# Attention in front of two mixtures of experts: later raw loads, the transposed q moved, high and low weight parts dealt out anew

## The chip, the cores and the metric

The kernel runs on one Trainium2 chip, on 8 cores at once. Each core has its own image of the batch (128 channels by 256 pixels) and does all the work for it, so the cores share nothing but the memory behind their DMAs. The time is the device time of the slowest core, in microseconds.

## The reference, cut to what matters

```python
x = x + conv(_ln_c(x), ...)                 # deformable attention, per image
t = _to_tokens(x)                           # 256 tokens of 128
t = t + ffn0(_ln_t(t), ...)                 # 8 experts, top 2, hidden 512
x = _from_tokens(t, x)
x = x + channel_mix(_ln_c(x), alpha, beta)  # softmax over channels
t = _to_tokens(x)
t = t + ffn1(_ln_t(t), ...)                 # 8 experts again
x = _from_tokens(t, x)

# conv: 8 heads of 16, a grid of 4 x 4 positions
q = einsum('oc,bchw->bohw', w_q, x)
t = gelu(oi[:, :, ::4, ::4] * w_off1 + b_off1)       # oi is q by groups
off = tanh(einsum('oc,bchw->bohw', w_off2, t)) * 4
kv_feats = grid_sample_bilinear(oi, grid + off)
k, v = split(einsum('oc,bchw->bohw', w_kv, kv_feats))
attn = softmax(einsum('bhid,bhjd->bhij', q * scale, k))
out = einsum('oc,bchw->bohw', w_out, attn @ v) + b_out

# an expert: every token goes through every expert, weighted by comb
h = gelu(x_flat @ w1[e].T + b1[e]);  out = out + comb[:, e:e+1] * (h @ w2[e].T + b2[e])
```

## The kernel before

The stages follow each other: attention, experts(0), channels (the channel mix), experts(1). Each engine has its own program written out by hand in these stages, and the engines meet at named semaphores; nothing is reordered by a scheduler.

The expert products are done in three passes, to be nearly as exact as float32: every weight is split into a rounded high part wh and a low part wl = raw - wh, and the activations likewise into xh, xl and hh, hl. A layer has 8 experts, an expert two pieces (W1 and W2, 128x512 each), so there are 32 pieces. The raw weights arrive by SyncE's DMAs in a ring of six slots (raw), an expert in each; a slot is loaded again when both low pieces of its old expert are done. High parts come in two ways: of experts 0 to 4 ScalarE rounds raw to wh (weights_hi, ten pieces), of the others GpSimd issues DMAs that cast on the way (its own weights_hi). Seven low pieces are VectorE's (LO_DVE), the others GpSimd's (weights_lo). The tables HI_PIECES, LO_PIECES and POOL_LO say how many pieces an engine does at which point of its program.

In attention x is loaded twice, as tokens (xt_in) and by channels (x_c). VectorE makes the statistics (bn_stats, bn_aggr, var), GpSimd the root (rstd, from var), VectorE the normalised tokens xn, TensorE their transpose. Then: q at 16 sampled pixels, gelu (tg), the offsets by a matmul over tm, tanh (th), distances (dist), the samples' weights smp, the sampled features (kvf_mm, masked in msk, summed to kvf), k and v (kbd, vbd), the scores, the softmax, its transpose attT, and the projection onto x1t, which already holds x. Then statistics, the second rstd, xn again and experts(0). The function root(m) is GpSimd's: root(1) is the second rstd.

TensorE's clock is kept up by matmuls of zeros into an unused bank: keep_clock(n) issues n of them, each 128x512 in bf16, and the table KEEP says how many at which place. ScalarE's functions need tables, which load_table fetches (Gelu and Tanh together, then Exp for the softmax, then Gelu again).

```python
def weights_lo(count):
    for i in [next(pieces) for _ in range(count)]:
        pool.wait_ge(*loaded(i // 2))
        pool.wait_ge(*rounded(i))
        tt(w_rows(wl, i), raw_rows(i), w_rows(wh, i).bitcast(F32), ALU.subtract)
```

## Time and profile before

| | us |
|---|---|
| median of 3 runs | 96.05 (95.58 to 96.38) |
| the profiled execution | 95.85 |
| its span on the slowest core (core 5) | 94.1 |
| spans of all cores | 91.2 to 94.1 |
| TensorE matmul busy in core 5 | 82.3 (88%) |
| VectorE, ScalarE, GpSimd busy | 61.2, 59.3, 49.8 |

The span runs from the first to the last instruction of a core; the time of the execution is 1.75 us longer. The profile is one execution, and an engine's share of busy time is a mean over stages that have different limits. The matmuls of zeros count as busy TensorE time.

### The profile page before, as it was taken

What the parts mean: (1) busy time and instruction counts of PE and PEld (TensorE: products, weight loads), DVE (VectorE), ACT (ScalarE), POOL (GpSimd) and SP (SyncE); (2) the same over time, 40 slices, a digit from 0 to 9 for tenths busy, and PEclk for the clock granted to TensorE, in tenths of its full rate; (3) what the DMA queues carried; (4) which work ended last, traced back from release to release, by engine and by line L of the source; (5) the groups of instructions that cost most, each with busy time, mean ns of one, the idle gap of its engine ahead of it and who ended that gap; (6) DMA issues with size and microseconds to landing.
All of it is one profiled execution on the core that took longest, in us unless ns stands there. A gap on an engine that the chain in (4) does not pass through costs nothing.

```text
span 94.1 us, 1701 instructions; the slowest of 8 cores (91.2 to 94.1 us)
## 1 busy us (share of the span) xinstructions
PE 82.3 (88%) x560; PEld 67.4 (72%) x560; DVE 61.2 (65%) x170; ACT 59.3 (63%) x139; POOL 49.8 (53%) x58
## 2 busy tenths in 40 slices
PE   6919974698999999999999799589999999999960
PEld 2316631675379998999999744236997999999950
DVE  0152267866539762749997767555678759989790
ACT  2303399369349869999799303522997699697900
POOL 1030132910692769999999257188006989633300
PEclk9996699759999999999999999999999999999997
DMA  0989999999999999769892502400000000000001
GB/s 9 207 218 313 307 314 312 317 291 300 314 287 312 347 343 310 204 209 312 272 359 54 200 0 54 169 7 0 0 0 0 3 0 0 7 0 0 0 0 56
DMA packets 4616, 15.06 MB, mean 160 GB/s; under 512 B 512, under 2 KB 1152, under 8 KB 4608
## 3 DMA queue, kind: packets, MB, share of 16 engines
q1 hardware_dynamic: 2736, 8.78, 30.3%
q0 software_dynamic: 1584, 5.77, 19.8%
q10 hardware_dynamic: 288, 0.41, 2.1%
q8 instruction: 4, 0.07, 0.3%
q14 instruction: 4, 0.03, 0.3%
HBM read 14.83 MB, written 0.13 MB: 159 GB/s over the span
## 4 chain that ended last, share of the span: by engine, by line
PE 39%; POOL 22%; issue 17%; DVE 9%; ACT 6%; DMA 4%; POOLq 0%; DVEq 0%; ACTq 0%
POOL wl L886 16%; PE pY L424 5%; PE pY L426 4%; PE pY L425 4%; DMA xt_in<-in_xt 4%; PE pH L424 4%; PE pH L425 4%; PE pH L426 4%; POOL acc L912 3%; PE pH L315 3%; DVE wl L660 3%; POOL rstd L896 2%; ACT wh L540 2%; ACT L533 1%; DVE xn L677 1%
## 5 line engine op out<-in xcount | busy, mean ns | idle before, releaser
L886 POOL TENSOR_TENSOR wl<-raw,wh 128x512 fp32r<-128x512 f32 x25 | 31.6, 1284 | 8.5 <-DVE comb L824 5.9
L603 ACT ACTIVATE pH<-pH,par 128x256 f32<-128x256 f32 x60 | 24.1, 453 | 3.4 <-PE pH L458 2.1
L836 DVE TENSOR_TENSOR hl<-pH,hh 128x512 fp32r<-128x512 f32 x30 | 20.4, 690 | 8.0 <-ACT hh L612 4.4
L315 PE MATMUL pH<-idle 128*128 128x512 bf16 x65 | 18.8, 423 | 0.9 <-DVE idle L866 0.9
L424 PE MATMUL pY<-hh,wh 128*128 128x256 f32 x64 | 18.7, 291 | 0.2 <-DVE hl L836 0.2
L426 PE MATMUL pY<-hl,wh 128*128 128x256 f32 x64 | 17.8, 279 | 0.0
L425 PE MATMUL pY<-hh,wl 128*128 128x256 f32 x64 | 17.8, 279 | 0.0
L424 PE MATMUL pH<-xh,wh 128*128 128x256 f32 x56 | 16.0, 285 | 0.0
L426 PE MATMUL pH<-xl,wh 128*128 128x256 f32 x56 | 15.8, 283 | 0.0
L425 PE MATMUL pH<-xh,wl 128*128 128x256 f32 x56 | 15.8, 282 | 0.0
L612 ACT ACTIVATE hh<-pH 128x512 fp32r<-128x512 f32 x20 | 12.0, 600 | 1.7
L315 PEld LDWEIGHTS pH<-idle 128*128 128x128 bf16 x65 | 7.3, 116 | 7.9 <-issue 3.1
L424 PEld LDWEIGHTS pY<-hh,wh 128*128 128x128 f32 x64 | 12.1, 189 | 0.8 <-issue 0.8
L425 PEld LDWEIGHTS pY<-hh,wl 128*128 128x128 f32 x64 | 12.1, 189 | 0.0
L426 PEld LDWEIGHTS pY<-hl,wh 128*128 128x128 f32 x64 | 12.0, 188 | 0.0
L424 PEld LDWEIGHTS pH<-xh,wh 128*128 128x128 f32 x56 | 10.6, 190 | 0.0
L426 PEld LDWEIGHTS pH<-xl,wh 128*128 128x128 f32 x56 | 10.6, 189 | 0.0
L425 PEld LDWEIGHTS pH<-xh,wl 128*128 128x128 f32 x56 | 10.6, 189 | 0.0
L891 POOL DMA_DIRECT2D wh<-in_weights x11 | 6.2, 574 | 8.0 <-DMA raw<-in_weights 5.5
L912 POOL TENSOR_TENSOR acc<-acc,prod 128x256 f32<-128x256 f32 x10 | 7.4, 740 | 5.5 <-DVE prod L845 5.4
L896 POOL TENSOR_TENSOR rstd<-var,half 128x2 f32<-128x2 f32 x4 | 2.8, 708 | 12.7 <-DVE var L672 7.7
L845 DVE SCALAR_TENSOR_TENSOR prod<-pY,par,cb 128x256 f32<-128x256 f32 x16 | 7.6, 477 | 0.8 <-ACT cb L597 0.7
(205 smaller groups left out, 122.3 us busy)
## 6 DMA issues: line engine op xcount, KB each, us to landing
raw<-in_weights SPq DMA_DIRECT2D x16, 512.0 KB, 7.3
wh<-in_weights POOLq DMA_DIRECT2D x11, 512.0 KB, 6.9
par<-in_params ACTq DMA_DIRECT2D x1, 249.5 KB, 7.6
...
xt_in<-in_xt SPq DMA_DIRECT2D x1, 128.0 KB, 3.6
x_c<-in_x SPq DMA_DIRECT2D x1, 128.0 KB, 7.5
out<-x_moe SPq DMA_DIRECT2D x1, 128.0 KB, 1.7
```

The lines of the kernel that those rows point to most:

```text
L315: mm(pH[1][:], idle[:].to_broadcast([P, P]), idle[:].to_broadcast([P, 4 * P]), start=True, stop=True)
L424: mm(bank, hi, mh, start=first, stop=False)
L425: mm(bank, lo, mh, start=False, stop=False)
L426: return mm(bank, hi, ml, start=False, stop=last)
L603: last = fn(one, one, ACT.Gelu, bias=col(f"b1_{n}")[:, t:t + 1])
L612: fn(ring(hh, K), unit_bank(u), ACT.Copy).then_inc(hi_act, 1)
L836: tt(ring(hl, K), unit, ring(hh, K).bitcast(F32), ALU.subtract).then_inc(lo_done, 1)
L845: stt(prod[:, e % 2], pY[e % 2][:, 0:PIX], col(f"b2_{n}")[:, e:e + 1], cb[:, e], ALU.add, ALU.mult)\
L886: tt(w_rows(wl, i), raw_rows(i), w_rows(wh, i).bitcast(F32), ALU.subtract).then_inc(w_lo["pool"], 1)
L891: nc.gpsimd.dma_start(flat(wh[e // E][:, e % E]), weights_in[e // E, e % E])\
L896: tt(rstd[:], var[:], half[:], ALU.pow).then_inc(root_done, 1)
L912: tt(acc[:], (resid[n] if e == 0 else acc)[:], prod[:, e % 2], ALU.add).then_inc(acc_done, 1)
```

## The change

- SyncE waits until xt_in has landed before it issues the first raw load; ScalarE does the same with the second piece of the parameters, and its first table load comes ahead of that.
- The two matmuls for q transposed (qT) stand behind the offsets matmul, and their copy moves from VectorE to ScalarE, behind the distances.
- ScalarE does two high parts ahead of the Exp table load and four behind it, instead of six behind it; the one between vo and exp goes to the end, where there are four instead of three.
- VectorE has five low pieces instead of seven. It does one instead of two behind smp, none in the softmax, none after it, and one behind the first residual. GpSimd gets pieces 2 and 3, to be done when vbd is there, between its cast DMAs and its second rstd.
- The copy of the second half of attT moves from ScalarE to VectorE.
- Each bn_aggr follows its bn_stats directly, with a wait for it.
- Matmuls of zeros: 12 for 10 at the start, 7 for 9 behind the offsets, 1 new behind k and v, 7 for 6 in the softmax.

GpSimd, from the first rstd to the second and behind it. First the kernel before (wh<-in_weights is a cast DMA, w_in2 the landing of raw 2, var_done the statistics):

```order
L896 TENSOR_TENSOR rstd<-var,half 128x2 [waits var_done,pool_const]
L920 TENSOR_TENSOR xb<-x_c,par 128x256 [waits par_in,first_in,x_in]
L891 DMA wh<-in_weights 128x1024 [waits w_in2]
L891 DMA wh<-in_weights 128x1024 [waits w_in3]
L891 DMA wh<-in_weights 128x1024 [waits w_in4]
L891 DMA wh<-in_weights 128x1024 x4
L896 TENSOR_TENSOR rstd<-var,half 128x2 [waits var_done]
L886 TENSOR_TENSOR wl<-raw,wh 128x512 [waits w_hi,w_in2]
L886 TENSOR_TENSOR wl<-raw,wh 128x512 [waits w_hi,w_in3] x2
```

And the changed kernel, the same place:

```order
L898 TENSOR_TENSOR rstd<-var,half 128x2 [waits var_done,pool_const]
L922 TENSOR_TENSOR xb<-x_c,par 128x256 [waits par_in,first_in,x_in]
L893 DMA wh<-in_weights 128x1024 [waits w_in2]
L893 DMA wh<-in_weights 128x1024 [waits w_in3]
L893 DMA wh<-in_weights 128x1024 [waits w_in4]
L893 DMA wh<-in_weights 128x1024 x4
L888 TENSOR_TENSOR wl<-raw,wh 128x512 [waits w_hi,w_in1,vbd_done]
L888 TENSOR_TENSOR wl<-raw,wh 128x512 [waits w_hi,w_in1]
L898 TENSOR_TENSOR rstd<-var,half 128x2 [waits var_done]
L888 TENSOR_TENSOR wl<-raw,wh 128x512 [waits w_hi,w_in2]
```

Two low pieces, behind a wait for vbd, now stand between the cast DMAs and the rstd of root(1).

ScalarE, from the tanh to the copy of vo. Before (w_in0 is the landing of raw 0):

```order
L554 ACTIVATE th<-pA 128x256 [waits off_mm]
L559 ACTIVATE dist<-th,par 128x8x4 [waits th_done]
L559 ACTIVATE dist<-th,par 128x8x4 x3
L533 ACT_TABLE_LOAD
L533 ACTIVATE table_load<-half 128x1
L540 ACTIVATE wh<-raw 128x512 [waits w_in0] x2
L540 ACTIVATE wh<-raw 128x512 [waits w_in1] x2
L540 ACTIVATE wh<-raw 128x512 [waits w_in2] x2
L565 ACTIVATE vo<-pY 128x128 [waits vo_mm]
```

And now:

```order
L557 ACTIVATE th<-pA 128x256 [waits off_mm]
L562 ACTIVATE dist<-th,par 128x8x4 [waits th_done]
L562 ACTIVATE dist<-th,par 128x8x4 x3
L566 ACTIVATE qT<-pY 128x256 [waits qT_mm]
L543 ACTIVATE wh<-raw 128x512 [waits w_in0] x2
L536 ACT_TABLE_LOAD
L536 ACTIVATE table_load<-half 128x1
L543 ACTIVATE wh<-raw 128x512 [waits w_in1] x2
L543 ACTIVATE wh<-raw 128x512 [waits w_in2] x2
L571 ACTIVATE vo<-pY 128x128 [waits vo_mm]
```

The copy of qT and the two high parts of raw 0 moved ahead of the table load.

VectorE, from the offsets product to kvf. Before:

```order
L690 TENSOR_TENSOR tm<-tg,off_mask 128x256 [waits tg_done,dve_step]
L693 COPY qT<-pY 128x256 [waits qT_mm]
L695 TENSOR_SCALAR att_mask<-par 128x8
L699 SCALAR_TENSOR_TENSOR dist<-th,par 128x128 [waits th_done]
L699 SCALAR_TENSOR_TENSOR dist<-th,par 128x128
L703 SCALAR_TENSOR_TENSOR dist<-dist 128x256 [waits dve_step]
L706 TENSOR_SCALAR dist<-dist 128x384 [waits dist_done,dve_step]
L707 TENSOR_TENSOR smp<-dist 128x256 [waits dve_step]
L660 TENSOR_TENSOR wl<-raw,wh 128x512 [waits w_hi,w_in0] x2
L711 TENSOR_TENSOR msk<-pH,par 128x128 [waits kvf_mm]
L714 TENSOR_REDUCE kvf<-msk 128x16 [waits msk_done]
```

And now:

```order
L694 TENSOR_TENSOR tm<-tg,off_mask 128x256 [waits tg_done,dve_step]
L696 TENSOR_SCALAR att_mask<-par 128x8
L700 SCALAR_TENSOR_TENSOR dist<-th,par 128x128 [waits th_done]
L700 SCALAR_TENSOR_TENSOR dist<-th,par 128x128
L704 SCALAR_TENSOR_TENSOR dist<-dist 128x256 [waits dve_step]
L707 TENSOR_SCALAR dist<-dist 128x384 [waits dist_done,dve_step]
L708 TENSOR_TENSOR smp<-dist 128x256 [waits dve_step]
L665 TENSOR_TENSOR wl<-raw,wh 128x512 [waits w_hi,w_in0]
L712 TENSOR_TENSOR msk<-pH,par 128x128 [waits kvf_mm]
L715 TENSOR_REDUCE kvf<-msk 128x16 [waits msk_done]
L665 TENSOR_TENSOR wl<-raw,wh 128x512 [waits w_hi,w_in0]
```

The copy of qT is gone, and of the two low pieces between smp and msk one is left; the other follows kvf.

The diff, without the renamed semaphores:

```diff
 
 PIECES = 4 * E
-LO_DVE = (0, 1, 2, 3, 4, 24, 25)
+LO_DVE = (0, 1, 4, 24, 25)
 CAST_FROM = 5
...
 
 
-HI_PIECES = dict(samples=6, exp=1, x1t=3)
-LO_PIECES = dict(samples=2, kv=1, softmax=1, x1t=1, outer=2)
+HI_PIECES = dict(dist=2, samples=4, x1t=4)
+LO_PIECES = dict(samples=1, kv=1, resid=1, outer=2)
 POOL_CASTS_PACED = (2, 3, 4)
 POOL_CASTS_LATE = 4
-POOL_LO = dict(norm1=3, norm2=2, chexp=1, norm3=2)
+POOL_LO = dict(softmax=2, norm1=3, norm2=2, chexp=1, norm3=2)
 POOL_LO_WINDOW = ((2, 2, 2, 2, 1, 2), (2, 2, 2, 0, 0, 0))
 POOL_CASTS_WINDOW = ((1, 1, 1, 1, 0, 0), (0, 0, 0, 0, 0, 0))
 
-KEEP = dict(start=10, offsets=9, samples=4, softmax=6, norm=7, input=2, max=3, deT=2, outer=4, first=1, q=1)
+KEEP = dict(start=12, offsets=7, samples=4, kv=1, softmax=7, norm=7, input=2, max=3, deT=2, outer=4, first=1, q=1)
 LEAD = 4
...
         def _(sp):
             sp.dma_start(xt_in[:], xt).then_inc(xt_in_done, 16)
+            sp.wait_ge(xt_in_done, 16)
             for e in range(2 * E):
...
                 pe.wait_ge(xn_c_done, 1)
                 mm(pC[:, 0:PIX], col("wq"), xn_c[:], start=True, stop=True).then_inc(q_mm, 1)
-                for t in range(TT):
-                    last = mm(tile(pY[0], t), tile(xn_c, t), col("wq"), start=True, stop=True)
-                last.then_inc(qT_mm, 1)
 
...
                 mm(pA[:, 0:2 * GP], ones[:].to_broadcast([P, P]), tm[:].rearrange("p a g s -> p (a g s)"),
                    start=True, stop=True).then_inc(off_mm, 1)
+                for t in range(TT):
+                    last = mm(tile(pY[0], t), tile(xn_c, t), col("wq"), start=True, stop=True)
+                last.then_inc(qT_mm, 1)
 
...
                 mm(pA[:, POS:2 * POS], col("wv"), kvf[:], start=True, stop=True).then_inc(kv_mm, 1)
 
+                keep_clock(KEEP["kv"])
+
                 pe.wait_ge(q_sb, 1)
...
                 pe.wait_ge(vo_sb, 1)
                 for t in range(TT):
-                    pe.wait_ge(attT_sb, t + 1)
+                    pe.wait_ge((attT0_sb, attT1_sb)[t], 1)
                     mm(x1t[t], tile(attT, t), vo[:], start=False, stop=True).then_inc(x1t_mm, 1)
...
                               scale=OFFSET_SCALE * PIX_SCALE)
                 last.then_inc(dist_done, 1)
+                act.wait_ge(qT_mm, 1)
+                fn(qT[:], pY[0][:, 0:PIX], ACT.Copy).then_inc(qT_done, 1)
+                weights_hi(HI_PIECES["dist"])
                 load_table(ACT.Exp)
...
                 act.wait_ge(vo_mm, 1)
                 fn(vo[:], pY[0][:, 0:P], ACT.Copy).then_inc(vo_sb, 1)
-                weights_hi(HI_PIECES["exp"])
                 for t in range(TT):
...
                     fn(part, part, ACT.Exp).then_inc(exp_done, 1)
                 load_table(ACT.Gelu)
-                for t in range(TT):
-                    act.wait_ge(attT_mm, t + 1)
-                    fn(tile(attT, t), (pA, pH[0])[t][:, 0:P], ACT.Copy).then_inc(attT_sb, 1)
+                act.wait_ge(attT_mm, 1)
+                fn(tile(attT, 0), pA[:, 0:P], ACT.Copy).then_inc(attT0_sb, 1)
                 weights_hi(HI_PIECES["x1t"])
...
 
             act.dma_start(par[:, 0:FIRST_PARAMS], params[:, 0:FIRST_PARAMS]).then_inc(first_in, 16)
-            act.dma_start(par[:, FIRST_PARAMS:NCOL], params[:, FIRST_PARAMS:NCOL]).then_inc(par_in, 16)
             act.wait_ge(pool_const, 1)
             load_table(ACT.Gelu)
+            act.wait_ge(xt_in_done, 16)
+            act.dma_start(par[:, FIRST_PARAMS:NCOL], params[:, FIRST_PARAMS:NCOL]).then_inc(par_in, 16)
             act.wait_ge(first_in, 16)
...
                         dve.wait_ge(tok_mm[m - 1], t + 1)
                     nc.vector.bn_stats(bns[:, t], src[t]).then_inc(stats_done, 1)
-                dve.wait_ge(stats_done, (m + 1) * TT)
-                for t in range(TT):
+                    dve.wait_ge(stats_done, m * TT + t + 1)
                     last = nc.vector.bn_aggr(mv[:, t], bns[:, t])
...
                 tt(tm[:], spread(spread(tg[:], 1, HEADS), 1, 2), spread(off_mask[:], 3, POS), ALU.mult)\
                     .then_inc(tm_done, 1)
-                dve.wait_ge(qT_mm, 1)
-                nc.vector.tensor_copy(qT[:], pY[0][:, 0:PIX]).then_inc(qT_done, 1)
-
                 ts(att_mask[:], group, ATT_SCALE, None, ALU.mult)
...
                 tt(kbd[:], spread(pA[:, 0:POS], 1, HEADS), spread(att_mask[:], 2, POS), ALU.mult).then_inc(kbd_done, 1)
                 tt(vbd[:], spread(pA[:, POS:2 * POS], 1, HEADS), spread(group, 2, POS), ALU.mult).then_inc(vbd_done, 1)
-                weights_lo(LO_PIECES["softmax"])
 
...
                 for t in range(TT):
                     tt(heads(att, t), heads(att, t), spread(heads(rs, t), 2, POS), ALU.mult).then_inc(att_done, 1)
-                weights_lo(LO_PIECES["x1t"])
+                dve.wait_ge(attT_mm, 2)
+                nc.vector.tensor_copy(tile(attT, 1), pH[0][:, 0:P]).then_inc(attT1_sb, 1)
 
...
                     dve.wait_ge(x1c_mm, 1)
                     tt(resid[0][:], pC[:, 0:PIX], xb[:], ALU.add).then_inc(resid_done, 1)
+                    weights_lo(LO_PIECES["resid"])
                 else:
...
                 weights_hi(1)
             weights_hi(POOL_CASTS_LATE)
+            pool.wait_ge(vbd_done, 1)
+            weights_lo(POOL_LO["softmax"])
             root(1)
...
```

## Rows read from the trace of the kernel before

**Rows 1.** Spans and granted TensorE clocks of three cores.

```profile
core 1: 91.2 us, clock 0.994
core 2: 92.5 us, clock 0.975
core 5: 94.1 us, clock 0.958
```

**Rows 2.** Busy time, core 5: width, PE, PEld, DVE, ACT, POOL, clock, DMA, GB/s.

```profile
25.00:53.00 28.00, 27.15 (x220) 25.75 (x218) 20.00 (x49) 22.78 (x53) 24.06 (x25) 1.00 0.88 276
```

**Rows 3.** GpSimd: start, us, what, [idle before, us, releaser]; last row core 2, others core 5.

```profile
16.62 2.64 POOL L891 DMA_DIRECT2D wh<-in_weights  x5 [1.57 <-DMA raw<-in_weights]
24.29 0.72 POOL L896 TENSOR_TENSOR rstd<-var,half 128x2 f32<-128x2 f32 x1 [5.02 <-ACT wh L540]
31.77 2.55 POOL L886 TENSOR_TENSOR wl<-raw,wh 128x512 fp32r<-128x512 f32 x2
22.71 0.72 POOL L896 TENSOR_TENSOR rstd<-var,half 128x2 f32<-128x2 f32 x1 [4.31 <-ACT wh L540]
```

**Rows 4.** TensorE, core 5, in order of time.

```profile
0.93 3.91 PE L315 MATMUL pH<-idle 128*128 128x512 bf16 x10 [0.93 <-DVE idle L866]
...
6.75 0.50 PE L321 MATMUL pH<-par,xn 128*128 128x128 f32 x2 [1.91 <-DVE xn L677]
...
9.27 1.06 PE L337 MATMUL pY<-par,acc 128*128 128x128 f32 x4
10.12 1.02 PE L341 MATMUL pA<-tm,ones 128*128 128x256 f32 x2
...
13.64 0.68 PE L349 MATMUL pH<-smp,qT 128*128 128x128 f32 x4 [0.53 <-DVE smp L707]
...
16.75 0.37 PE L356 MATMUL pA<-kvf,par 128*128 128x16 f32 x2 [1.56 <-DVE kvf L714]
...
22.70 0.46 PE L381 MATMUL pB<-vo,attT 128*128 128x128 f32 x2 [0.35 <-ACT attT L574]
...
23.65 1.69 PE L315 MATMUL pH<-idle 128*128 128x512 bf16 x7
```

**Rows 5.** TensorE, core 1: the first transposes and the first projection.

```profile
6.30 0.49 PE L321 MATMUL pH<-par,xn 128*128 128x128 f32 x2 [1.16 <-DVE xn L677]
...
19.86 0.46 PE L381 MATMUL pB<-vo,attT 128*128 128x128 f32 x2 [0.30 <-ACT attT L574]
```

**Rows 6.** Two short stretches of core 5, columns as in rows 2.

```profile
7.60:7.80 0.20, 0.20 (x1) 0.20 (x2) 0.00 (x0) 0.20 (x1) 0.00 (x0) 0.50 0.77 245
11.00:11.20 0.20, 0.20 (x3) 0.08 (x1) 0.00 (x0) 0.02 (x1) 0.00 (x0) 1.00 0.85 348
```

**Rows 7.** DMA issues with KB and us to landing: core 5, last row core 6.

```profile
par<-in_params ACTq DMA_DIRECT2D x1, 249.5 KB, 7.6
xt_in<-in_xt SPq DMA_DIRECT2D x1, 128.0 KB, 3.6
xt_in<-in_xt SPq DMA_DIRECT2D x1, 128.0 KB, 2.7
```

**Rows 8.** Two stretches at the start of core 5, columns as in rows 2.

```profile
1.00:2.00 1.00, 1.00 (x3) 0.37 (x4) 0.00 (x0) 0.34 (x1) 0.00 (x0) 1.00 0.00 0
2.00:5.00 3.00, 2.84 (x8) 0.86 (x6) 0.57 (x3) 1.15 (x2) 0.00 (x0) 1.00 0.81 178
```

**Rows 9.** VectorE, core 5: smp to msk, and the second bn_stats pair.

```profile
13.07 0.43 DVE L707 TENSOR_TENSOR smp<-dist 128x256 f32<-128x256 f32 x1
14.71 1.29 DVE L660 TENSOR_TENSOR wl<-raw,wh 128x512 fp32r<-128x512 f32 x2 [1.21 <-ACT wh L540]
15.92 0.28 DVE L711 TENSOR_TENSOR msk<-pH,par 128x128 f32<-128x128 f32 x1
...
23.42 0.30 DVE L667 BATCH_NORM_STATS2 bns<-pH 128x6 f32<-128x128 f32 x1
```

**Rows 10.** The first raw load of core 5 alone.

```profile
DMA to landing us min/median/max: 7.4/7.4/7.4
```

More of the change, by code:

```diff
@@ L230, in metaformer @@
         exp_done, att_done, vo_mm, vo_sb = sem("exp_done"), sem("att_done"), sem("vo_mm"), sem("vo_sb")
-        attT_mm, attT_sb, xb_done, x1t_mm, x1c_mm = (sem("attT_mm"), sem("attT_sb"), sem("xb_done"), sem("x1t_mm"),
-                                                     sem("x1c_mm"))
+        attT_mm, attT0_sb, attT1_sb, xb_done = sem("attT_mm"), sem("attT0_sb"), sem("attT1_sb"), sem("xb_done")
+        x1t_mm, x1c_mm = sem("x1t_mm"), sem("x1c_mm")
         x2t_mm, xnc_mm, max_done, mean_done = sem("x2t_mm"), sem("xnc_mm"), sem("max_done"), sem("mean_done")
@@ L335, in attention @@
                 mm(pC[:, 0:PIX], col("wq"), xn_c[:], start=True, stop=True).then_inc(q_mm, 1)
+                pe.wait_ge(tm_done, 1)
+                mm(pA[:, 0:2 * GP], ones[:].to_broadcast([P, P]), tm[:].rearrange("p a g s -> p (a g s)"),
+                   start=True, stop=True).then_inc(off_mm, 1)
                 for t in range(TT):
@@ L338, in attention @@
                 last.then_inc(qT_mm, 1)
-                pe.wait_ge(tm_done, 1)
-                mm(pA[:, 0:2 * GP], ones[:].to_broadcast([P, P]), tm[:].rearrange("p a g s -> p (a g s)"),
-                   start=True, stop=True).then_inc(off_mm, 1)
                 keep_clock(KEEP["offsets"])
```

## The prediction

> **What bounds the kernel now.** I read the spans of the cores first [rows 1]: the slowest, core 5, takes 94.1 us, its neighbours 91 to 92.5. Core 5 also shows the lowest granted clock. Then the stretch of the first expert loop [rows 2]: TensorE works 27.15 of 28.00 us at full clock. The expert loops are TensorE's; attention, ahead of them, is a chain of waits, and that is where the change lies. So I split the span at one instruction that every core has: GpSimd's second rstd, which releases the normalised tokens that the first experts need. It starts at 24.29 us in core 5 and at 22.71 us in core 2 [rows 3]. 94.1 - 24.29 = 69.8 us, and 92.5 - 22.71 = 69.8 us: **what follows that rstd costs the same in both cores**, and the difference between cores is all made in attention. The question is when the second rstd starts in the changed kernel, and what TensorE's clock does behind it.
>
> Attention in core 5 is 2.4 us longer than in core 1, from the first transposes (6.75 and 6.30) to the first output projection (22.70 and 19.86): 15.95 against 13.56 us [rows 4, 5]. Of that, a stretch at half clock explains a part: TensorE idled 1.91 us before its transposes [rows 4], was at 0.50 at 7.6 us and back at 1.00 at 11.0 [rows 6]. Core 1 shows what attention takes with the clock mostly held.
>
> **The parts of the change.**
>
> Raw loads behind x. In core 5 the tokens (xt_in) take 3.6 us from issue to landing, in core 6 only 2.7 [rows 7]. With nothing else in flight but the first parameters, I take the good core's 2.7 for all: landing at 0.75 + 2.7 = 3.45 instead of 4.35 us, 0.9 us for core 5. The transposes would follow 2.4 us behind the landing as now (4.35 to 6.75), so at 5.85 us. TensorE must also get through its dummy matmuls: ten took 3.91 us from 0.93 [rows 4], two more at the mean of 0.39 end at 5.6 us. Both give about **5.9 us** with the 0.1 of the statistics below. The 1.91 us of idle time goes, and with it, I expect, the early fall of the clock.
>
> The price stands in the DMA rows. Nothing moves before 2.00 us, though the first issue is at 0.75; between 2.00 and 5.00 us 178 GB/s moved, 534 KB [rows 8]. 280 KB of them are xt_in and the first parameters; the other 254 KB are loads that now wait. Issued at 3.45, their first bytes flow 1.25 us later at 4.7 and some 60 KB move by 5.00. So the stream is late by at least 194 KB, 0.65 us at some 300 GB/s. At the most it is late by the shift of raw's first issue, 1.17 to 3.45, which is 2.3 us, less the 0.9 us that 280 KB ahead of it took: 1.4 us. I take **1.1 us, between 0.65 and 1.4**. The Trainium skill ("DMA: Bandwidth & Descriptors", section "Anatomy of one DMA — SWDGE (gpsimd) path") states a fixed cost of about 2.0 us per transfer beside the bytes, measured for GpSimd's queue; a wait on a landing puts this cost in series, and as an estimate by that page the stream would be 2 us late instead of 1.1, and the sum below 0.9 us higher. The second piece of the parameters waits in the same way on ScalarE; from issue to landing it takes 7.6 us [rows 7], so it is there at some 11 us, and the kv product, which needs it, comes at 13.5: covered.
>
> q transposed behind the offsets. In core 5 two matmuls (four records from 9.27) stand before the offsets matmul at 10.12 [rows 4]: 0.85 us at half clock. At full clock it would be half of that or nothing, since VectorE's product (tm) comes at nearly the same time. With the early clock held I count 0, at most 0.43. The copy of qT now stands on ScalarE behind the distances and is covered by VectorE's own steps up to smp.
>
> High parts ahead of the table load, one low piece instead of two. VectorE finished smp at 13.50 us, then waited 1.21 us for ScalarE's first wh, which stood behind the table load, and did two pieces in 1.29 us; only then came msk, at 15.92 [rows 9]. TensorE had delivered the sampled features at 13.64 + 0.68 = 14.3 [rows 4]. Now two wh stand ahead of the table load and one piece of 0.69 us is left: smp ends 13.50, wh is there at 13.6, the piece is issued through by 14.3, msk follows at 14.35. **1.57 us gained** on the path. It hangs on raw 0 having landed; issued at 1.17 it took 7.4 us [rows 10], so 8.6, and is due 1.1 us later at 9.7, when ScalarE, in the new timeline, comes to it at 10.5. If it were late by 1 us more, 0.2 us of the gain would go.
>
> In the softmax, two pieces leave VectorE (VectorE stood idle before mx with its piece there, so nothing), and the second attT copy moves to VectorE, beside ScalarE's. The first copy still waits for the table load: 0. The clock: TensorE idled 1.56 us before the kv product [rows 4], a gap that closes with msk. Core 1 held its clock through the softmax, so I take core 1's pace for all.
>
> Statistics: each bn_aggr now has a wait of its own and the second bn_stats stands behind the first. One bn_stats takes 0.30 us and its twin starts 0.22 behind it [rows 9]; the aggregate between them can push the second by a tenth or so, at most by 0.30. I take 0.12, four times, of which two (before the channel mix and before the second experts) lie on the path: **0.2 us**. Piece 4 behind the residual stands where VectorE waited for the gates' logits; 0, at most the piece's own 0.69 less that wait.
>
> Then attention would give: core 1's first projection at 19.86, less 6.30 - 5.9 = 0.4, less 1.57: 17.9 us. From there to the rstd core 5 took 22.70 to 24.29, 1.59 us; plus 0.12. **The second rstd could start at 19.6 us**, 4.7 us before core 5's.
>
> **But it stands behind two low pieces on GpSimd.** Five cast DMAs, each a busy instruction, begin when raw 4 has landed: 16.62 us, 2.64 us long [rows 3]. In the kernel before GpSimd then had 5 us of slack. Now raw 4 is 1.1 us late, and two pieces (2.55 us a pair [rows 3]) are queued before the rstd: 16.62 + 1.1 + 2.64 + 2.55 = **22.9 us**. The wait on vbd_done is long past by then (15 us). VectorE waits for rstd, and TensorE for VectorE. So the gain of attention, 4.7 us, is cut to 24.29 - 22.9 = 1.4 us.
>
> And TensorE stands idle meanwhile. Its seven dummy matmuls ended 2.64 us behind the projection (22.70 to 25.34), which puts their end at 20.5; its transposes follow the rstd by 1.2 us, at 24.1: 3.6 us of nothing. In core 5 an idle time of 1.91 us was followed by 3.4 us at half clock [rows 4, 6]. If the clock falls here, it falls into the first experts, where TensorE is the bound [rows 2]. Wholly inside the loop it costs half of 3.4, 1.7 us; if it falls while the engine still stands idle, little. I take **0.8, between 0 and 1.7**.
>
> **The sum**, against the profiled execution: 22.9 + 69.8 + 0.2 + 0.8 = 93.7 us of span, 0.4 under 94.1. The execution of 94.1 us of span took 95.85, so 95.45, say **95.5**. The median of the three runs is 96.05, 0.2 above the profiled one, which is inside their own spread (95.58 to 96.38).
>
> The Trainium skill ("GPSIMD Engine Reference", section "1. Specifications") says that GpSimd shares its SBUF interfaces with VectorE and contends with VectorE instructions that have two SBUF inputs. The pieces now run beside the softmax; a pair of now takes 2.55 us while VectorE works 20 of 28 us beside it [rows 2, 3], and no price by the page is in the sum.
>
> **The rivals.**
> A, the forecast: GpSimd late, part of a clock fall. 95.5, its own range 94.8 to 96.5. Chance 0.47.
> B, GpSimd late but the clock holds or falls unseen, and the stream is only 0.65 us late: 22.4 + 69.8 + 0.2 = 92.4 of span, 94.2 in time. For it: core 1 idled 1.16 us before its transposes [rows 5] and kept its clock, 0.994 over the whole span [rows 1]. Against: the gap here is three times that. Chance 0.2.
> C, GpSimd is not late: raw 4 lands earlier than I think, or casts are issued faster, and attention's gain comes through. At 19.6 the span is 89.6, the time 91.4. Against it: even with no delay of the stream, 16.62 + 5.19 = 21.8. Chance 0.08.
> D, slower: the clock falls as the expert loop begins, all 3.4 us of it in dense work, after an idle gap that the change makes. It decides from the gap TensorE has before its transposes; price 1.7, with the stream 1.4 us late: 23.2 + 69.8 + 0.2 + 1.7 = 94.9, 96.7 in time, and with the page's 2 us more it passes 97. Chance 0.15.
> E, the change doesn't do what it says: xt_in lands no earlier, as its packets are ahead of raw's anyway. Then TensorE's early idle time stays, but the rstd is GpSimd's all the same, so 95.5 again or 0.5 more. Chance 0.1.
>
> **How the numbers follow.** About 1% (1 us) is what a measurement of this kernel can tell from no change. Faster, under 95.1: B's 0.18, C's 0.08, a quarter of A's 0.47, and E's 0.02 make 0.40. Slower, over 97.0: half of D, and the ends of A and E, 0.15. Same: 0.45. The range leaves out C and half of B's end below and the top of D: 93.3 to 97.1.
>
> **What would show it.** First transposes near 5.9 us in all cores; msk within 0.1 us of the samples' matmul; GpSimd without idle time between its last cast and the second rstd, which starts at 22 to 23.4 us though var was there at 19.6; a gap of 3 us on TensorE before the second transposes, a granted clock of 0.5 for some 3 us near 24 us; raw 4's cast issue at 17 to 18 us. The prediction is wrong if the rstd waits for var again (then attention took all the gain, and the time is near 92), or if raw 4 lands as early as before.

## The result, and the profile after

| | before | after |
|---|---|---|
| median of 5 runs each, same chip, us | 96.05 (95.46 to 96.38) | 99.13 (99.07 to 100.27) |
| the profiled execution, us | 95.85 | 99.24 |
| span of the slowest core, us | 94.1 (core 5) | 97.4 (core 2) |
| spans of all cores, us | 91.2 to 94.1 | 92.7 to 97.4 |

The changed kernel is slower: 1.034 times the time before, 95% interval 1.027 to 1.041. I had forecast 95.5 us, and 99.1 lies outside the range of 93.3 to 97.1. Some executions of any of these kernels are several per cent longer at a lower clock; the medians are of all executions, the ratios and intervals leave those out. As with [rows 1], first the spans and clocks, here of the slowest core, of the fastest, and of core 5:

```profile
core 1: 92.7 us, clock 1.000
core 2: 97.4 us, clock 0.947
core 5: 94.7 us, clock 0.982
```

The page follows the chain of work that ended last back from the last instruction. Its shares of the span by engine, first before (core 5), then after (core 2):

```profile
PE 39%; POOL 22%; issue 17%; DVE 9%; ACT 6%; DMA 4%; POOLq 0%; DVEq 0%; ACTq 0%
PE 29%; POOL 26%; issue 19%; DMA 16%; DVE 4%; SPq 2%; ACT 0%; POOLq 0%; DVEq 0%
```

GpSimd's share, most of it low pieces, was large before and has grown a little, from 22 to 26%. What is new is the 16% of DMA, 14% of it raw loads: the chain now goes from GpSimd's casts back to a landing.

The slowest core in order of time (start, us, what, and in brackets the idle time before and its releaser), from the tokens' statistics to the first low piece behind the second rstd. These rows answer to [rows 3, 4, 9]:

```profile
3.33 0.29 DVE L672 BATCH_NORM_STATS2 bns<-xt_in 128x6 f32<-128x128 f32 x1 [2.43 <-DMA xt_in<-in_xt]
...
5.94 0.39 PE L322 MATMUL pH<-par,xn 128*128 128x128 f32 x2
...
11.23 0.68 DVE L665 TENSOR_TENSOR wl<-raw,wh 128x512 fp32r<-128x512 f32 x1
12.18 0.29 DVE L712 TENSOR_TENSOR msk<-pH,par 128x128 f32<-128x128 f32 x1 [0.26 <-PE pH L350]
...
18.91 1.69 PE L316 MATMUL pH<-idle 128*128 128x512 bf16 x7
19.40 0.17 DVE L676 TENSOR_SCALAR var<-mv 128x2 f32<-128x2 f32 x1
19.47 2.65 POOL L893 DMA_DIRECT2D wh<-in_weights  x5 [2.91 <-DMA raw<-in_weights]
22.10 2.52 POOL L888 TENSOR_TENSOR wl<-raw,wh 128x512 fp32r<-128x512 f32 x2
24.54 0.74 POOL L898 TENSOR_TENSOR rstd<-var,half 128x2 f32<-128x2 f32 x1
25.24 3.72 POOL L888 TENSOR_TENSOR wl<-raw,wh 128x512 fp32r<-128x512 f32 x3
25.32 0.41 DVE L681 TENSOR_SCALAR xn<-pB,mv,rstd 128x128 f32<-128x128 f32 x1 [5.75 <-POOL rstd L898]
...
25.79 0.79 PE L322 MATMUL pA<-par,xn 128*128 128x128 f32 x2 [5.19 <-DVE xn L681]
27.70 1.82 DVE L665 TENSOR_TENSOR wl<-raw,wh 128x512 fp32r<-128x512 f32 x1
...
29.82 0.17 DVE L782 COPY logit<-pB 128x16 f32<-128x16 f32 x1 [0.30 <-PE pB L429]
```

The reader is to see three things. Attention did get its gain: the first transposes at 5.94, msk no longer held by a second piece, var done at 19.57 where core 5 had needed over 24 us. Then GpSimd waits for raw 4 until 19.47, issues its casts, does its two pieces, and comes to the rstd at 24.54; VectorE and TensorE stand idle for over 5 us. And the last rows: a low piece (piece 4, behind the residual) that takes VectorE 0.68 us like the one at 11.23 takes 1.82 here, beside three pieces of GpSimd. In this core that delays nothing, since VectorE then waits 0.30 us for TensorE.

The clock in the same core, with the columns of [rows 2] (width; busy time and instructions of PE, PEld, DVE, ACT, POOL; clock; DMA share; GB/s):

```profile
21.00:22.80 1.80, 0.00 (x0) 0.00 (x0) 0.00 (x0) 0.00 (x0) 1.80 (x4) 1.00 1.08 296
22.80:33.00 10.20, 7.21 (x32) 6.49 (x33) 5.84 (x22) 3.66 (x9) 6.43 (x7) 0.50 1.06 313
33.00:36.00 3.00, 3.00 (x26) 3.00 (x26) 2.31 (x4) 1.76 (x5) 2.88 (x3) 0.98 0.99 343
```

TensorE idled from 20.60, and for 10.2 us the granted clock was 0.50 (1.2 GHz); 7.2 us of that were matmuls. Core 5 was back sooner: it had 20 matmul records in 4 us from 25.00 and 35 in the next four:

```profile
25.00:29.00 4.00, 4.00 (x20) 3.29 (x20) 2.85 (x7) 1.59 (x4) 2.98 (x3) 0.58 1.09 320
29.00:33.00 4.00, 4.00 (x35) 4.00 (x35) 3.41 (x17) 3.77 (x10) 1.39 (x2) 1.00 1.05 322
```

Core 1 kept full clock, and shows something else. GpSimd's two pieces run from 19.95 to 22.48, and VectorE's var, an instruction on 128x2 numbers that takes 0.17 us elsewhere, takes 3.16 and ends with them:

```profile
19.35 3.16 DVE L676 TENSOR_SCALAR var<-mv 128x2 f32<-128x2 f32 x1
19.95 2.53 POOL L888 TENSOR_TENSOR wl<-raw,wh 128x512 fp32r<-128x512 f32 x2
22.59 0.72 POOL L898 TENSOR_TENSOR rstd<-var,half 128x2 f32<-128x2 f32 x1
23.29 4.19 POOL L888 TENSOR_TENSOR wl<-raw,wh 128x512 fp32r<-128x512 f32 x3
...
23.81 0.65 PE L322 MATMUL pA<-par,xn 128*128 128x128 f32 x2 [3.27 <-DVE xn L681]
```

All eight cores by the split of the prediction, at the second rstd (the rest is span less rstd; gap is TensorE's idle time before the transposes behind it; half is the time at clock 0.50 behind the rstd's gap, from windows and mean clocks):

| core | third cast | var done | rstd | rest | gap | half |
|---|---|---|---|---|---|---|
| 0 | 18.04 | 19.89 | 23.11 | 73.1 | 3.44 | 6.8 |
| 1 | 17.33 | 22.51 | 22.59 | 70.1 | 3.27 | 0 |
| 2 | 19.47 | 19.57 | 24.54 | 72.9 | 5.19 | 10.2 |
| 3 | 16.94 | 22.12 | 22.20 | 73.0 | 2.67 | 6.8 |
| 4 | 18.20 | 19.55 | 23.26 | 72.9 | 3.93 | 6.8 |
| 5 | 18.50 | 20.07 | 23.56 | 71.1 | 3.84 | 3.4 |
| 6 | 18.08 | 19.97 | 23.14 | 71.1 | 3.39 | 3.4 |
| 7 | 17.23 | 22.41 | 22.49 | 73.0 | 2.81 | 6.8 |

Before, the third cast stood at 15.75 to 16.71, the rest was 69.7 to 69.8 and the gap 0.17 in every core. So the slowest span grew from 24.29 + 69.8 to 24.54 + 72.9: the rstd gave nothing back, and the rest grew by 0.3, which I put down to the statistics, and by some 2.8 behind the fall of the clock.

### The profile page after: what moved, and what is told of

Read it like the earlier page. It is cut to its first block, busy times and chain, and to the rows that moved or that the text cites. A ratio compares the mean times of both kernels' runs of the same rounds, so it can differ in the third digit from the quotient of the medians.

```text
span 97.4 us, 1705 instructions; the slowest of 8 cores (92.7 to 97.4 us)
## 1 busy us (share of the span) xinstructions
PE 83.6 (86%) x562; PEld 68.2 (70%) x562; DVE 61.7 (63%) x168; ACT 59.6 (61%) x139; POOL 52.2 (54%) x60
## 4 chain that ended last, share of the span: by engine, by line
PE 29%; POOL 26%; issue 19%; DMA 16%; DVE 4%; SPq 2%; ACT 0%; POOLq 0%; DVEq 0%
POOL wl L888 18%; DMA raw<-in_weights 14%; PE pY L427 4%; PE pY L429 4%; PE pY L428 4%; PE pH L427 4%; PE pH L429 3%; PE pH L428 3%; POOL acc L914 3%; DMA xt_in<-in_xt 3%; POOL wh L893 2%; POOL rstd L898 2%; SPq L303 2%; PE pB L503 1%; PE pA L503 1%
## 5 line engine op out<-in xcount | busy, mean ns | idle before, releaser
L888 POOL TENSOR_TENSOR wl<-raw,wh 128x512 fp32r<-128x512 f32 x27 | 34.1, 1286 | 8.5 <-DVE comb L826 5.9
L316 PE MATMUL pH<-idle 128*128 128x512 bf16 x67 | 19.9, 431 | 0.9 <-DVE idle L868 0.9
L427 PE MATMUL pH<-xh,wh 128*128 128x256 f32 x56 | 16.8, 300 | 0.0
L429 PE MATMUL pH<-xl,wh 128*128 128x256 f32 x56 | 16.5, 295 | 0.0
L428 PE MATMUL pH<-xh,wl 128*128 128x256 f32 x56 | 16.5, 294 | 0.0
L427 PEld LDWEIGHTS pH<-xh,wh 128*128 128x128 f32 x56 | 11.5, 205 | 0.0
L428 PEld LDWEIGHTS pH<-xh,wl 128*128 128x128 f32 x56 | 11.3, 203 | 0.0
L429 PEld LDWEIGHTS pH<-xl,wh 128*128 128x128 f32 x56 | 11.3, 201 | 0.0
```

Source lines behind the costliest of these rows:

```text
L316: mm(pH[1][:], idle[:].to_broadcast([P, P]), idle[:].to_broadcast([P, 4 * P]), start=True, stop=True)
L427: mm(bank, hi, mh, start=first, stop=False)
L428: mm(bank, lo, mh, start=False, stop=False)
L429: return mm(bank, hi, ml, start=False, stop=last)
```

## The experiments

All ratios are against the kernel before, run on the same chip beside each; an interval holds 95%. First, what the expectations call T1: the prediction's mechanism, the rstd queued on GpSimd behind casts and pieces, and the clock's fall in the gap. T4, formed after the first batch, is a second one: VectorE instructions that take two inputs from SBUF, and the tensor_scalar var with one, are held while GpSimd's pieces run back to back. T2, T3, T5, T6 and T7 in the expectations are rivals, each explained where it stands. The experiments ran in three batches on three chips, so their times are best compared by the ratios.

**The pieces behind the rstd.**

```diff
-            pool.wait_ge(vbd_done, 1)
-            weights_lo(POOL_LO["softmax"])
             root(1)
+            weights_lo(POOL_LO["softmax"])
```

> The changed kernel with GpSimd's two new low pieces (2 and 3) behind its second rstd instead of ahead of it; nothing else differs. The two pieces take 2.5 us. Theory T1 (GpSimd's queue sets the second rstd, TensorE stands idle meanwhile and its clock falls into the expert loop): the rstd starts 2.5 us earlier, right behind the last cast DMA, at 19.6 to 22.1 us instead of 22.2 to 24.5; TensorE's gap shrinks by the same; span = rstd + 70 + what the clock costs (0.3 to 3.2 us), so 92.5 to 95 us on the slowest core, 94.5 to 97 in time. Rival T2 (the late raw loads and the expert loop's supply are what costs, not GpSimd's order): the time stays within 1 us of the changed kernel's 99.1.

Measured: 98.36 us (97.68 to 99.16), 1.040 (1.027 to 1.053). The rstd came at 19.7 to 21.5, as expected, 2 to 3 us earlier; and nothing was won, since the rest grew to 71.4 to 74.8 at a clock of 0.977 to 0.999. The reason is in core 5:

```profile
22.02 6.21 POOL L888 TENSOR_TENSOR wl<-raw,wh 128x512 fp32r<-128x512 f32 x5
...
24.03 0.41 DVE L773 TENSOR_TENSOR resid<-pH,xb 128x256 f32<-128x256 f32 x1
24.36 4.43 DVE L665 TENSOR_TENSOR wl<-raw,wh 128x512 fp32r<-128x512 f32 x1
...
29.67 0.69 DVE L838 TENSOR_TENSOR hl<-pH,hh 128x512 fp32r<-128x512 f32 x1
```

VectorE's piece 4 takes 4.43 us instead of 0.68 and ends 0.6 us behind the last of GpSimd's five, about its own length; resid, which reads one input from PSUM (pH), is not held. Behind it stand the gates and the first hl, and TensorE waits for hl (engine and line, waited for: us, times, longest):

```profile
PE pY L427 <- DVE hl L838: 3.2, 2, 3.0
```

Six of the eight cores look like this. In the other two, cores 4 and 7, the rstd had waited for var, piece 4 took 0.76 us, GpSimd's five 6.72, and the rest was 71.4 against 73.3 to 74.8: in the same execution, the held piece is worth 2 to 3 us. T1 alone missed this time; T2's figure, within 1 us of 99.1, came true, but not by its mechanism, since TensorE waits for hl and not for weights. T4 was formed here.

**No wait for x** (the waits of SyncE and of ScalarE on xt_in taken out).

```diff
-            sp.wait_ge(xt_in_done, 16)
...
-            act.wait_ge(xt_in_done, 16)
```

> The changed kernel without the two waits on xt_in (SyncE issues raw at once, ScalarE the second parameters, still behind the first table load). T1: raw 4 lands some 1 to 3 us earlier, GpSimd's casts begin at 15.7 to 16.7 us, its rstd at 21 to 22; the statistics reach var at about 20 to 20.5, so the gap of TensorE is 1 to 2 us and the clock falls in few cores: span 91.5 to 93.5, time 93.3 to 95.3. T2 (GpSimd's order does the harm by itself, the landing of raw has little part in it): the rstd moves by under 0.7 us and the time stays above 97.5.

Measured: 97.47 us (97.05 to 99.63), 1.025 (1.010 to 1.041). The third cast came at 15.95 to 17.39 and the rstd at 21.2 to 22.7, near T1's 21 to 22. In the profiled execution all eight clocks fell (0.946 to 0.964) after gaps of 1.5 to 2.7 us, and the rest was 72.8 to 73.1, so the time is 2 us above T1's range. In all eight cores var was held as well: it took 1.4 to 2.6 us and ended with GpSimd's two pieces.

**A longer bridge of zeros**: 16 more behind attention, so that TensorE isn't idle.

```diff
-                keep_clock(KEEP["norm"])
+                keep_clock(KEEP["norm"] + 16)
```

> The changed kernel with 16 more matmuls of zeros (3.4 us at full clock) behind the attention, where TensorE waits for the late rstd. T1: the rstd stays where it is (22.2 to 24.5), the clock no longer falls behind it, and the span is rstd + 70.1: about 94.6 for the worst core, 96.4 in time, 2.7 us under the changed kernel. Rival T3 (the 3 us beyond the late rstd come from elsewhere, such as GpSimd and VectorE slowing each other at the piece behind the residual): the clock is 1.0 and the time still about 99.

Measured: 98.08 us (median of four), 1.017 (1.000 to 1.034) from the two executions of 96.39 and 96.9. The other two, not profiled, took 99.25 and 100.72, each with one core of 97.5 us or more at a clock of 0.982 or 0.965; why these two stayed long with the bridge isn't known. In the profiled execution, of 96.9 us, all clocks are at 0.993 to 1.000, the rest is 70.2 to 70.9, and the rstd as late as ever, at 24.30 in core 2. In the same core the zeros and the transposes:

```profile
19.50 5.19 PE L316 MATMUL pH<-idle 128*128 128x512 bf16 x23
25.54 0.65 PE L322 MATMUL pA<-par,xn 128*128 128x128 f32 x2 [0.85 <-DVE xn L681]
```

The clock's share is thereby shown: with the gap filled the rest of core 2 is 70.8 instead of 72.9, 2.1 us less. What is left has another cause. Piece 4 is held in core 2 here too (1.97 us), as in cores 0, 1 and 5, all with a rest of 70.8 to 70.9; in cores 3 and 6 it took 0.68 and 0.75, and the rest is 70.2.

**The pieces in GpSimd's wait for raw 4**: behind the second paced cast and without their wait for vbd, then the rstd, then the cast of raw 4 and the late ones.

```diff
-            for e in POOL_CASTS_PACED:
+            for e in POOL_CASTS_PACED[:2]:
...
-            weights_hi(POOL_CASTS_LATE)
-            pool.wait_ge(vbd_done, 1)
             weights_lo(POOL_LO["softmax"])
             root(1)
+            pool.wait_ge(*loaded(POOL_CASTS_PACED[2]))
+            weights_hi(1)
+            weights_hi(POOL_CASTS_LATE)
```

> The changed kernel with GpSimd's order mended: the two low pieces stand behind the second paced cast DMA, where GpSimd waits for raw 4 anyway, then the second rstd, and only then the cast DMA that waits for raw 4 and the four late ones. T1: the rstd starts when var is there, at 19.5 to 19.8 us, TensorE has no gap beyond its zeros, the clock holds: span 89.5 to 91, time 91.5 to 93, 4% under the kernel before. T2: the casts' delay of 2 to 4 us is given back in the expert loops as waits for weights, and the time is above 95.

Measured: 98.1 us (97.96 to 99.21), 1.035 (1.023 to 1.048). GpSimd's queue no longer held the rstd, which started 0.08 us behind var in all cores; yet in four cores it came at 22.3 to 23.3, because the pieces now met the softmax. Core 1:

```profile
17.68 2.94 DVE L740 TENSOR_TENSOR att<-att,rs 128x128 f32<-128x128 f32 x2
17.77 2.48 POOL L888 TENSOR_TENSOR wl<-raw,wh 128x512 fp32r<-128x512 f32 x2
```

Two products that take 0.49 us in the slowest core of the changed kernel, and 0.50 in its core 1, take 2.94. In the four other cores the rstd came at 19.8 to 20.6 and the clock held, yet the rest was 71.4 to 71.5. T1's time missed by 5 us, and T4 got its second place.

**The pieces undone, with and without the wait for x.** Both give pieces 2 and 3 back to VectorE, in its softmax and behind it, and leave all else of the change; the second also takes out the two waits, as above.

```diff
-LO_DVE = (0, 1, 4, 24, 25)
-LO_PIECES = dict(samples=1, kv=1, resid=1, outer=2)
-POOL_LO = dict(softmax=2, norm1=3, norm2=2, chexp=1, norm3=2)
+LO_DVE = (0, 1, 2, 3, 4, 24, 25)
+LO_PIECES = dict(samples=1, kv=1, softmax=1, x1t=1, resid=1, outer=2)
+POOL_LO = dict(norm1=3, norm2=2, chexp=1, norm3=2)
...
+                weights_lo(LO_PIECES["softmax"])
...
+                weights_lo(LO_PIECES["x1t"])
...
-            pool.wait_ge(vbd_done, 1)
-            weights_lo(POOL_LO["softmax"])
             root(1)
```

> The changed kernel with only GpSimd's two new low pieces undone (VectorE does them as in the kernel before); the loads still wait for xt_in. T1: the casts begin when raw 4 lands, 16 to 19.5 us, and end 2.65 us later, so in most cores the rstd starts at var, 19.5 to 20.1, and in the worst at 21 to 22 with a gap of 1 to 2 us and in some executions a fall of the clock (up to 3 us): time 93 to 96.5, under the changed kernel by 3 or more and near the kernel before. If instead the wait alone made all of the loss (T6), it stays above 98.

> The changed kernel with two parts undone: VectorE does low pieces 2 and 3 again (one in the softmax, one ahead of the second attT copy) so that GpSimd has none ahead of its second rstd, and no load waits for xt_in. T1 (GpSimd's pieces and late casts are what costs): the casts end by 20 us, the rstd starts with var at 20 to 21 us, TensorE has no gap, span = rstd + 70, so 90.5 to 91.5 on the slowest core and 92.2 to 93.5 in time, 2 to 3 us under the kernel before. Rival T5 (the rest of the change, such as the statistics in series, the piece behind the residual and the later zeros, is worth nothing or less): 95.5 or more.

Measured: 94.27 us (93.9 to 96.67), 0.985 (0.983 to 0.987) with the wait; 92.89 us (92.5 to 93.0), **0.971 (0.969 to 0.974)** without. Core 2 without the wait:

```profile
16.51 2.64 POOL L893 DMA_DIRECT2D wh<-in_weights  x5 [1.15 <-DMA raw<-in_weights]
20.27 0.17 DVE L674 TENSOR_SCALAR var<-mv 128x2 f32<-128x2 f32 x1
20.53 0.72 POOL L898 TENSOR_TENSOR rstd<-var,half 128x2 f32<-128x2 f32 x1 [1.37 <-DVE var L674]
...
21.75 0.65 PE L321 MATMUL pA<-par,xn 128*128 128x128 f32 x2 [0.28 <-DVE xn L679]
```

Here the rstd waits for var again (19.6 to 20.5 in all cores), the rest is 70.2 to 70.5, and no clock falls. With the wait, the third cast came at 15.95 to 18.59; in five of eight cores, where T1 had expected only the worst, the casts alone held the rstd to 20.8 to 21.2. Two of the five executions took 96.5 and 96.7 us, with core 7 at 94.7 to 94.9 us and a clock of 0.964, and are not in the ratio.

The profiled execution with the wait prices piece 4 alone, since no clock fell below 0.994. First core 0, whose rstd waited for var, then core 5, whose rstd stood straight behind the casts:

```profile
19.36 0.72 POOL L900 TENSOR_TENSOR rstd<-var,half 128x2 f32<-128x2 f32 x1 [0.76 <-DVE var L676]
20.05 4.20 POOL L890 TENSOR_TENSOR wl<-raw,wh 128x512 fp32r<-128x512 f32 x3
22.36 0.75 DVE L665 TENSOR_TENSOR wl<-raw,wh 128x512 fp32r<-128x512 f32 x1
...
21.21 0.76 POOL L900 TENSOR_TENSOR rstd<-var,half 128x2 f32<-128x2 f32 x1
21.91 3.75 POOL L890 TENSOR_TENSOR wl<-raw,wh 128x512 fp32r<-128x512 f32 x3
24.25 1.97 DVE L665 TENSOR_TENSOR wl<-raw,wh 128x512 fp32r<-128x512 f32 x1
```

The rest is 70.2 in the three cores like core 0 and 70.8 to 70.9 in the five like core 5. So a held piece 4, which the change put there, costs 0.6 to 0.7 us, even with no piece of GpSimd's added.

**Each of the two alone, added to the kernel before.** The wait for x (its lines as above, added, and with them the second parameters behind the first table load, as in the change); and two pieces on GpSimd ahead of root(1), where VectorE keeps its other five, two behind smp, one behind the softmax.

```diff
-LO_DVE = (0, 1, 2, 3, 4, 24, 25)
+LO_DVE = (0, 1, 4, 24, 25)
...
-LO_PIECES = dict(samples=2, kv=1, softmax=1, x1t=1, outer=2)
+LO_PIECES = dict(samples=2, kv=0, softmax=0, x1t=1, outer=2)
...
+            pool.wait_ge(vbd_done, 1)
+            weights_lo(2)
             root(1)
```

> The kernel before with only the two waits on xt_in (raw and the second parameters behind the tokens). T1: the transposes start at 5.6 to 5.9 us in all cores, the early fall of the clock of single cores goes, the samples still wait for two low pieces, var is at 21 to 22, the casts end at 19 to 22: the rstd starts at 21.5 to 22.2 in the worst core instead of 22.7 to 24.3, time 93.5 to 95. T6 (the wait by itself costs): ScalarE and GpSimd stand for raw 2 to 4 and the time is above 97.

> The kernel before with only low pieces 2 and 3 moved from VectorE to GpSimd, ahead of its second rstd (VectorE keeps two pieces behind smp and one behind the softmax). The casts end at 18.4 to 19.3 us there, the two pieces at 21 to 22. T1 (queue order alone): var comes at 21.4 to 24.2 anyway, so nothing is late, the time is that of before, 95 to 96.4. T4 (a VectorE instruction that reads two SBUF operands is held while GpSimd's pieces run back to back): the softmax's last product and var are held up to 2.5 us, the rstd starts 1 to 2.5 us later than before, TensorE's clock falls in more cores: 97 to 99.

Measured: the wait alone 94.88 us (93.62 to 99.53), 0.985 (0.980 to 0.991); rstd behind var at 21.8 to 22.1 in all cores, rest 69.8 to 70.1. The third cast came at 16.9 to 19.3 instead of 15.75 to 16.7, so the wait by itself makes raw 4 late; nothing was queued behind it that mattered, and the wait gained 1.5%. The pieces alone 97.47 us (97.02 to 98.33), 1.021 (1.017 to 1.026). Its core 2, against 0.49 us for the products elsewhere:

```profile
19.26 3.54 DVE L740 TENSOR_TENSOR att<-att,rs 128x128 f32<-128x128 f32 x2
19.91 2.53 POOL L886 TENSOR_TENSOR wl<-raw,wh 128x512 fp32r<-128x512 f32 x2
...
25.54 0.72 POOL L896 TENSOR_TENSOR rstd<-var,half 128x2 f32<-128x2 f32 x1 [3.11 <-DVE var L672]
```

GpSimd is idle 3.11 us before this rstd: its queue isn't late at all. From the start of the products to the rstd it is 6.28 us here and 6.16 in core 1, against 2.90 and 2.78 before: that is the hold. It isn't all of the loss. In the slowest, core 4 (95.7 us), var took 2.13 us, but GpSimd's pieces ended only at 22.97 and the rstd started at 23.08, so the queue alone would have made it as late; the clock fell behind a gap of 2.12 us, and the rest was 72.6. And in cores 0, 3, 6 and 7 smp already started at 12.3 to 13.3 us, late ahead of everything that the edit touches, as in core 5 of the kernel before (13.07).

**Is it the piece, or any such instruction?** The first experiment again, with piece 4 given to GpSimd as well. If VectorE's piece were costly by itself, this would be faster; if VectorE is held, the next instruction with two inputs in SBUF takes its place.

```diff
-LO_DVE = (0, 1, 4, 24, 25)
-LO_PIECES = dict(samples=1, kv=1, resid=1, outer=2)
-POOL_LO = dict(softmax=2, norm1=3, norm2=2, chexp=1, norm3=2)
+LO_DVE = (0, 1, 24, 25)
+LO_PIECES = dict(samples=1, kv=1, resid=0, outer=2)
+POOL_LO = dict(softmax=2, norm1=4, norm2=2, chexp=1, norm3=2)
```

> The run with the two pieces behind the rstd (a1), but VectorE's piece 4, behind the residual, is given to GpSimd too, so VectorE has no large instruction that reads two SBUF operands while GpSimd's six pieces run back to back. T4 (such an instruction is held until GpSimd's pieces are through): VectorE's 4.4 us at that place are gone, TensorE's wait for hl of 3.0 us shrinks; but the small routing instructions (shift of two columns of top, the marks) read two SBUF operands as well and come while GpSimd has 7.5 us of pieces, so part of it moves there: they take 2 to 4 us instead of 0.2. Rstd to end 72 to 75 us as in a1. If holding is not what happens (T7, a slow piece for a reason of its own), every routing instruction lasts under 0.3 us and rstd to end is 70.

Measured: 99.65 us (99.01 to 100.19), 1.045 (1.039 to 1.050). In core 2 the next in line, a subtraction of 128x2 numbers that takes 0.16 us in the first experiment, takes 3.71 and ends with GpSimd's sixth piece (22.77 + 7.43 = 30.20):

```profile
22.77 7.43 POOL L888 TENSOR_TENSOR wl<-raw,wh 128x512 fp32r<-128x512 f32 x6
...
26.25 0.24 DVE L784 MAX8 top<-logit 128x8 f32<-128x8 f32 x2
26.52 3.71 DVE L787 TENSOR_TENSOR shift<-top 128x2 f32<-128x2 f32 x1
30.15 0.08 DVE L792 MATCH_VALUE_LOAD top_at<-top,logit 128x8 f32 x1
```

T4 had named this before the run. MAX8, with one input in SBUF, isn't held in the midst of the same row. Six cores look like core 2 (3.69 to 3.72 us); in cores 0 and 4, whose rstd had waited for var, shift took 1.29 and 1.30. The rest is 72.4 to 76.1, a little over the expected 72 to 75.

**Two versions on the way to a better kernel**: the best of the above with the old statistics (first cut), and the kernel with the wait but without the pieces, with the rstd and three pieces ahead of the cast of raw 4 (second cut).

```diff
-                    dve.wait_ge(stats_done, m * TT + t + 1)
+                dve.wait_ge(stats_done, (m + 1) * TT)
+                for t in range(TT):
```

```diff
-            for e in POOL_CASTS_PACED:
+            for e in POOL_CASTS_PACED[:2]:
...
-            weights_hi(POOL_CASTS_LATE)
             root(1)
             weights_lo(POOL_LO["norm1"])
+            pool.wait_ge(*loaded(POOL_CASTS_PACED[2]))
+            weights_hi(1)
+            weights_hi(POOL_CASTS_LATE)
```

> c3 (no pieces ahead of the rstd, no waits on xt_in) with the statistics as in the kernel before: both bn_stats, one wait, both bn_aggr. My price for the series was 0.12 us each time, so rstd to end goes from 70.2 to 69.95 us and the time falls by 0.2 to 0.3 us, under what the timing can tell; if the series costs nothing or gains, rstd to end stays at 70.2 or grows.

> c4 (loads wait for xt_in, VectorE does pieces 2 and 3) with GpSimd's second rstd and the three pieces behind it ahead of the cast DMA that waits for raw 4 and of the four late casts. T1: the late landing of raw 4 no longer matters, the rstd starts at var in all cores, 19.3 to 20.4 us, rstd to end 70.2: span 89.5 to 90.6, time 91.4 to 92.6, up to 1 us under c3. If the casts, now issued from 25 us on, are missed later, TensorE waits for weights in an expert loop and rstd to end is over 71.

Measured: 92.94 us (92.06 to 93.16), 0.974 (0.972 to 0.977), rest 69.9 to 70.0 against 70.2 to 70.5; and 92.77 us (92.31 to 95.66), 0.975 (0.971 to 0.978), rstd behind var at 19.5 to 20.3 in all cores. Core 2 of the latter, where the cast of raw 4 and those behind it start at 24.79, and the rest is 70.2 to 70.5 all the same:

```profile
19.95 0.72 POOL L900 TENSOR_TENSOR rstd<-var,half 128x2 f32<-128x2 f32 x1 [3.11 <-DVE var L676]
20.65 4.20 POOL L890 TENSOR_TENSOR wl<-raw,wh 128x512 fp32r<-128x512 f32 x3
24.79 3.25 POOL L895 DMA_DIRECT2D wh<-in_weights  x6
```

All three of the best, 92.8 to 92.9 us, are some 3% faster than the kernel before and 6% faster than the changed one; the 0.25 us that the old statistics save shows in the rest but not in the time, and the last one wasn't up to 1 us faster than the best, as expected, but the same.

The four kernels that differ only in pieces and wait, by ratio:

| | pieces 2, 3 on GpSimd | on VectorE |
|---|---|---|
| wait for x | 1.034 (the change) | 0.985 |
| no wait | 1.025 | 0.971 |

The two pieces cost about 5% with the wait and without it. The wait costs about 1% with the pieces on VectorE; with them on GpSimd the two intervals overlap (1.027 to 1.041, 1.010 to 1.041). Added to the kernel before, the same wait gained 1.5%: it pays where nothing that matters stands behind raw 4's cast. What else the change holds is worth 3%; no run takes that apart further.

## Why the prediction was wrong, point by point

The time was missed by two terms of the sum that were too small, the delay of raw 4 (1.64 us) and the fall of the clock (1.95 us), the larger one. Two further steps, both about VectorE beside GpSimd, were priced at nothing; they hardly count in the slowest core of the changed kernel, and decide several of the experiments.

- **The split at the second rstd** held: 69.7 to 69.8 us of rest in every core before, and 70.1 in the core after that kept its clock and whose piece 4 wasn't held (0.74 us). It carried every reading here; that rests on the clock and on VectorE not being held, as the runs with other rests show.
- **Attention's gain** held: xt_in landed in 2.6 to 2.9 us (forecast 2.7), first transposes at 5.84 to 6.14 us (5.9), var at 19.55 to 20.07 in the five cores where nothing held it (19.6). The second piece of the parameters came in time. The statistics cost some 0.3 us (0.2); the old ones gave 0.25 back.
- **The queue on GpSimd was the right mechanism, with its delay too small.** The first failed step is "Now raw 4 is 1.1 us late", between 0.65 and 1.4. Worked out for core 5, where it was in fact 1.9 us, the third cast moving from 16.62 to 18.50, it was as much as 3.7 us in core 2 (15.75 to 19.47), and 0.3 in the least. The wait added alone shows the same spread. The slowest core sets the time, and I carried a middle delay worked out on one core. So 24.54 instead of 22.9: **1.64 us**. Of the Trainium skill's fixed cost of about 2.0 us per transfer ("DMA: Bandwidth & Descriptors", "Anatomy of one DMA — SWDGE (gpsimd) path"), cited ahead, the delay of core 5 comes close, and that of core 2 doesn't; the page measured it on GpSimd's queue, and this wait is on SyncE's.
- **The clock's fall was mis-sized.** The second failed step is "I take 0.8, between 0 and 1.7", taken from one early stretch of 3.4 us at half clock. The stretches came as 3.4, 6.8 and 10.2 us, and the rest grew beyond 70.1 by 1.0, 2.9 and 2.75 us. In core 2 the half clock began at 22.80, so 3.0 us of it fell into the gap; in cores 5 and 6, with 3.4, part of the 1.0 can be the held piece 4 and not the clock. **1.95 us.** With the 0.1 of the statistics: 93.7 + 1.64 + 1.95 + 0.1 = 97.4, the span measured. Rival D had this mechanism; its price of 1.7 us was 1 us short, and its time of 96.7 2.4 us short of the measured one.
- **The shared access to SBUF was cited and given no price.** That was a third failed step, "no price by the page is in the sum", on the ground that a pair takes 2.55 us while VectorE works beside it. That row shows what GpSimd pays, and it is VectorE that paid: 3.16 us for var in core 1, and likewise in cores 3 and 7, where var was done at 22.1 and 22.4. In the changed kernel this is mostly hidden, since the rstd stands behind the same pieces in any case. It is why moving the pieces, ahead of raw 4 or behind the rstd, gave nothing, and it made the rstd 3.4 us later in two cores when the pieces were added to the kernel before.
- **Piece 4 behind the residual** was put at 0, at most 0.69 us less a wait. Held, it took 1.8 to 2.0 us, and at full clock this costs 0.6 to 0.7 us of the rest; in the slowest core VectorE had to wait for TensorE behind it all the same (0.30 us).
- The other signs of rival A came: GpSimd had no idle time between its casts and the rstd, in core 2 the gap was 5.19 us instead of 3 to 3.6, and the wait for vbd never counted (vbd was done at 14.16).

What stays open: why raw 4's landing spreads over 2.5 us between cores when the first raw load waits, and over 1.4 or less when it doesn't; why a hold can begin 0.6 us ahead of the first piece, beside the last cast (19.35 and 19.95 in core 1); and what lets VectorE through at other times, as in core 1 at 23.29, where three pieces took 4.19 us instead of 3.72 and VectorE wasn't held. One regularity is on record: in the changed kernel, and with the pieces undone, piece 4 was held in just the five cores whose rstd stood straight behind GpSimd's own work, and not in the three whose rstd had waited for var; with the pieces behind the rstd it was six and two. In the run with more zeros cores 4 and 7 don't fit, with 1.03 and 1.14 us behind such a wait, and no run tests it.
